# First norm of an attention layer by a quadratic form of its inputs, and q, k, v and the residual from 100 stacked bf16 rows

**Profile.** The page is one execution under the profiler, slowest core; times in us unless marked ns, Lnnn a source line. Parts: engine busy times, 40 slices in busy tenths (PEclk is TensorE's granted clock), DMA queues, the critical chain, the costliest instruction groups (busy, mean ns, idle before and its releaser), DMA issues. The chain is left out here.

```text
span 1137.4 us, 31156 instructions
## 1 busy us (share of the span) xinstructions
PE 1074.7 (94%) x10460; PEld 885.7 (78%) x10460; DVE 938.3 (82%) x2414; ACT 811.5 (71%) x1995; POOL 251.6 (22%) x465
## 2 busy tenths in 40 slices
PE   2799999999999999999999999968999999999997
PEld 1577787777777877877877877737888888888886
DVE  4678888888888888898888888736888888888887
ACT  4377777777777777777777777735777777777775
POOL 2234243334324233333324324100000000000000
PEclk9899999999999999999999999978999999999999
DMA  2222332322322332322232232110111111111111
GB/s 56 78 79 70 93 82 68 100 70 79 86 77 73 91 85 68 97 71 74 81 88 83 70 93 71 52 33 10 48 49 49 50 47 47 47 48 48 50 50 38
DMA packets 89382, 75.38 MB, mean 66 GB/s; under 512 B 42880, under 2 KB 81928, under 8 KB 89232
## 3 DMA queue, kind: packets, MB, share of 16 engines
q1 hardware_dynamic: 89232, 73.39, 23.2%
HBM read 40.08 MB, written 32.77 MB: 64 GB/s over the span
## 5 line engine op out<-in xcount | busy, mean ns | idle before, releaser
L542 DVE TENSOR_REDUCE mx<-ps_s 125x2 f32<-125x500 f32 x512 | 345.4, 676 | 90.3 <-PE ps_s L696 86.0
L427 ACT ACTIVATE pt<-ps_st 125x500 f32<-125x500 f32 x512 | 302.3, 592 | 29.0 <-PE ps_st L718 29.0
L914 ACT ACTIVATE hid<-ps_h,b_sel 128x250 f32<-128x250 f32 x512 | 198.1, 470 | 60.2 <-PE ps_h L1054 59.6
L716 PE MATMUL ps_st<-stacks 100*125 100x250 bf16 x1024 | 233.0, 280 | 5.3 <-ACT pt L427 0.3
L696 PE MATMUL ps_s<-stacks 96*125 96x250 bf16 x1024 | 196.4, 274 | 5.4 <-DVE mx L542 3.4
L718 PE MATMUL ps_st<-diag,identb 125*125 125x125 bf16 x1024 | 197.7, 219 | 0.0
L1054 PE MATMUL ps_h<-xt_all,ws 128*128 128x250 bf16 x1536 | 186.6, 271 | 0.0
L1064 PE MATMUL ps_e<-hid_h,ws 128*128 128x250 bf16 x1024 | 185.2, 270 | 0.4 <-DVE hid_l L987 0.4
L1054 PEld LDWEIGHTS ps_h<-xt_all,ws 128*128 x1536 | 149.8, 98 | 15.9 <-issue 0.2
L716 PEld LDWEIGHTS ps_st<-stacks 100*125 100x125 bf16 x1024 | 139.8, 137 | 27.6 <-ACT pt L427 20.9
L987 DVE TENSOR_TENSOR hid_l<-hid,hid_h 128x1000 bf16<-128x1000 f32 x128 | 153.7, 1201 | 4.4
(11 more groups left out here) (136 smaller groups left out, 1621.2 us busy)
## 6 DMA issues: line engine op xcount, KB each, us to landing
scratch<-parts SPq DMA_DIRECT2D x64, 250.0 KB, 3.2
stacks<-scratch SPq DMA_DIRECT2D x128, 125.0 KB, 2.7
stacks<-scratch SPq DMA_DIRECT2D x128, 62.5 KB, 2.8
h_rows<-h_all SPq DMA_DIRECT2D x64, 125.0 KB
h_ring<-h_rows SPq DMA_DIRECT2D x64, 125.0 KB
out_h<-out_sb SPq DMA_DIRECT2D x64, 125.0 KB
wf<-in_w SPq DMA_DIRECT2D x16, 256.0 KB, 3.8
x_raw<-in_x SPq DMA_DIRECT2D x16, 125.0 KB, 3.0
```

What stands on the lines that cost most here:

```text
L427: act.activation(pt[0:P, h, :, :].rearrange("p a t -> p (a t)"), ps_st[h % 2][0:P, 0:NT * T], ACT.Exp, scale=LAMBDA).then_inc(s_exp, 1)
L542: dve.tensor_reduce(mx[0:P, h * NT:(h + 1) * NT], ps_s[h % 2][0:P, 0:NT * T].rearrange("p (a t) -> p a t", a=NT), AX_X, ALU.max).then_inc( ...
L716: pe.matmul(dst, head(1, row, h, ROWS_ALL, t * P, P), head(0, row, h, ROWS_ALL, 0, T), start=True, stop=True)
L914: last = act.activation(hid[:, k, c, :], ps_h[2 * k + half][:, j * T:(j + 1) * T], ACT.Gelu, bias=b1_sel[:, c, k, b:b + 1])
```

**Starting point.**

| | us |
|---|---|
| median of 3 runs | 1139.57 (1139.33 to 1139.57) |
| the profiled execution / its span | 1139.23 / 1137.4 |
| busy over the span: TensorE, VectorE, ScalarE, GpSimd | 1074.7, 938.3, 811.5, 251.6 |
| 300 to 700 us, VectorE: statistics of the first norm (36 rows) | 17.5 |
| the same: aggregates of both norms; the two small steps behind them | 17.2; 12.4 and 11.8 |
| the same: residual addition; the differences; the sum of both averages | 14.9; 3.6; 3.7 |
| 300 to 700 us, ScalarE: norm 1; embedding out of PSUM; turned norm out of PSUM | 32.5; 13.4; 14.1 |
| 300 to 700 us, VectorE idle, waiting for the scores of TensorE | 42.5 |
| 300 to 700 us, TensorE idle, waiting for the normed attention output | 4.6 |
| landing of a transfer through memory (q and k parts out, their rows in) | 3.2, 2.7 |

**Task.**

```python
x_diff = concatenate([0, xt[:, 1:] - xt[:, :-1]], axis=1)
x_emb = einsum('btc,dc->btd', x_diff, W_ve) + b_ve
x_smooth = (ewma(x_emb) + flip(ewma(flip(x_emb)))) * 0.5      # alpha = 0.1, along t
h = einsum('btd,ed->bte', x_smooth, W_lin) + b_lin

n = (h - mean(h)) / sqrt(var(h) + 1e-5)                       # over the 128 features
q, k, v = split(einsum('bsh,oh->bso', n, w_qkv))              # 8 heads of 16
p = softmax(q @ k.T / 4 + bias)                               # bias: recency, from positions
h = h + einsum('bsh,oh->bso', p @ v, w_out) + b_out
h = h + ffn(norm(h))                                          # 8 experts, top 2, gelu
```

**Change tried.** The variance of a token's features is a quadratic form of its 32 smoothed channels, so it is computed from these for four rows at once: a product with a 128 x 128 matrix (`spread_x`, made at the start from the weights), a multiplication with the inputs, a product that adds up each row's 32 channels (`own`), a power, a copy that repeats the result over 32 channels and a transpose. The smoothed channels, times the reciprocal deviation, are split into two bf16 parts, written to memory and read back as 100 rows for each row of x: 32 channels of the first part, 32 of the second, 32 of the first again, and four rows of the reciprocal deviation for the constant term. The weights, folded with the embedding, the mean and the linear layer, stand in 100 rows likewise (`w_in`). q, k and v are bf16 products of these rows. The residual is a product of the same kind from the unnormed channels, added into the projection in PSUM; ScalarE copies the result to `h_all`. The embedding product, the row by row statistics, the norm and its transposes are gone. The differences and the sum of the averages are on GpSimd. The pipeline begins at iteration -3 instead of -4, and the preparation of weights and of the first group stands before it.

```diff
 # SyncE
+            def normed_out(group):
+                sp.wait_ge(s_xql, group + 1)
...
+                sp.dma_start(xq_dram[group % 2], xq[:]).then_inc(s_xqw, 16)
+            def normed_rows(group):
+                sp.wait_ge(s_xqw, 16 * (group + 1))
...
+                for n, part in enumerate((0, 1, 0)):
+                    sp.dma_start(to[n * C:(n + 1) * C], of[0, part]).then_inc(s_xqr[group % 2], 16)
+                sp.dma_start(to[ROWS_X:ROWS_X + 3], of[1, 0, 0:3]).then_inc(s_xqr[group % 2], 16)
+                sp.dma_start(to[ROWS_X + 3:ROWS_IN], of[1, 1, 0:1]).then_inc(s_xqr[group % 2], 16)
             def iteration(i):
...
+                if begins:
+                    normed_out(ahead.group)
                 if new.exists:
                     parts_out(new)
                 if nxt.exists:
                     max_rows(nxt)
+                if begins:
+                    normed_rows(ahead.group)
                 if new.exists:
                     stack(new)
 # GpSimd
+            def deviation_of_inputs(group):
...
+                pool.tensor_tensor(rs1[0:P, :], ve1[0:P, :], power[0:P, :], ALU.pow).then_inc(s_rp1, 1)
+            def normed_low(group):
+                pool.wait_ge(s_xqh, group + 1)
+                pool.tensor_tensor(xq[:, 1, :, :], xh[:], xq[:, 0, :, :], ALU.subtract).then_inc(s_xql, 1)
 # ScalarE
+            def rstd_wide(group):
...
+                act.copy(rs_wide[0:P, :, :].rearrange("p t (u c) -> p (t u) c", u=U), of).then_inc(s_rw, 1)
+            def normed_high(group):
...
+                act.copy(xq[:, 0, :, :], xh[:]).then_inc(s_xqh, 1)
+            def h2_out(row):
+                act.wait_ge(s_prj, row.count())
...
+                act.copy(h_all[0:P, row.u, :], ps_tail[0:P, 0:NT * D]).then_inc(s_h2, 1)
 # VectorE
+            def spread_terms(group):
+                dve.wait_ge(s_gx, group + 1)
...
+                dve.scalar_tensor_tensor(y_q[:], ps_in[:, 0:T], spread_g[:, 0:1], xs[:, 0, :], ALU.add,
+                                         ALU.mult).then_inc(s_y, 1)
+            def variance_out(group):
...
+                dve.tensor_scalar(ve1[0:P, :], ps_in[0:P, 2 * D:2 * D + NT * U], spread_0[0:P, 0:1], None,
+                                  ALU.add).then_inc(s_ve1, 1)
+            def normed_inputs(group):
...
+                dve.tensor_tensor(xh[:], xs[:], wide(ps_in[:, 0:T]), ALU.mult).then_inc(s_xh, 1)
-            def residual(row):
...
-                dve.tensor_tensor(h, ps_tail[0:P, 0:NT * D], h, ALU.add).then_inc(s_h2, 1)
 # TensorE
-            def embed(row):
...
-                    last = pe.matmul(ps_in[0:P, t * D:(t + 1) * D], x_sum[:, t * P:(t + 1) * P],
-                                     w_emb[:, row.u % U, :], start=True, stop=True)
-            def turn_norm1(row):
...
-                turn(ps_in, lambda t: xn1[0:P, t, :]).then_inc(s_x1t, 1)
+            def spread_product(group):
+                pe.wait_ge(s_smooth, group * 2 + 1)
...
+                pe.matmul(ps_in[:, 0:T], spread_x[:], xs[:, 0, :], start=True, stop=True).then_inc(s_gx, 1)
+            def variance(group):
+                pe.wait_ge(s_y, group + 1)
                 for t in range(NT):
...
+                    last = pe.matmul(ps_in[0:P, 2 * D + t * U:2 * D + (t + 1) * U], y_q[:, t * P:(t + 1) * P], own[:],
+                                     start=True, stop=True)
+            def turn_rstd(group, max_out):
+                pe.wait_ge(s_rw, group + 1)
...
+                turn(ps_in, lambda t: rs_wide[0:P, t, :]).then_inc(s_rb, 1)
             def qk(row):
...
-                    last = pe.matmul(ps_qk[:, a * T:(a + 1) * T], w_att[:, a, :], x1t[:], start=True, stop=True)
+                    last = pe.matmul(ps_qk[:, a * T:(a + 1) * T], w_in[0:ROWS_IN, a, :],
+                                     xq_rows[0:ROWS_IN, row.group % 2, row.u % U, :], start=True, stop=True)
             def project(row):
...
-                    last = pe.matmul(ps_tail[0:P, t * D:(t + 1) * D], ot[:, t * P:(t + 1) * P], w_att[:, 3, :],
-                                     start=True, stop=True)
+                    pe.matmul(dst, ot[:, t * P:(t + 1) * P], w_out[:], start=True, stop=False)
+                    last = pe.matmul(dst, xe_rows[0:ROWS_IN, row.group % 2, row.u % U, t * P:(t + 1) * P],
+                                     w_in[0:ROWS_IN, 3, :], start=False, stop=True)
             def iteration(i):
...
                     if h == 0 and new.exists:
                         qk(new)
+                    if h == 0 and begins:
+                        spread_product(ahead.group)
                     if h == 1 and old.exists:
                         weigh(old, 1)
-                    if h == 1 and emb.exists:
-                        embed(emb)
+                    if h == 1 and begins:
+                        variance(ahead.group)
...
-                    if h == 6 and emb.exists:
-                        turn_norm1(emb)
+                    if h == 5 and begins:
+                        turn_rstd(ahead.group, nxt if nxt.exists else None)
```

More of the change, by code:

```diff
@@ L68, in constants @@
     krows[ROW_M:ROW_M + 2] = -1
-    return np.ascontiguousarray(np.concatenate([ident, diag.reshape(D, -1), qrows, krows], axis=1))
+    m = np.arange(D)
+    same = np.equal.outer(m // C, m // C) / np.float32(D)
+    own = np.equal.outer(m // C, np.arange(U)).astype(np.float32)
+    parts = np.zeros((D, 4), np.float32)
+    parts[:2 * C, 0] = parts[[ROWS_X, ROWS_X + 3], 0] = 1
+    parts[2 * C:ROWS_X, 1] = parts[ROWS_X + 1, 1] = parts[ROWS_X + 2, 2] = 1
+    parts[ROWS_X:ROWS_X + 3, 3] = 1
+    tables = (ident, diag.reshape(D, -1), qrows, krows, same.astype(np.float32), own, parts)
+    return np.ascontiguousarray(np.concatenate(tables, axis=1))
 class Row:
@@ L112, in run_pipeline @@
 def run_pipeline(iteration):
-    for i in range(-4, B + 2):
+    for i in range(-3, B + 2):
         iteration(Row(0, 0).plus(i))
@@ L120, in dma_count, with begins_group @@
     return row.first * (16 * each // RING) + 16 * each * (row.u // RING + 1)
-def precedes_group(row, u):
-    return row.exists and row.u % U == u and (not row.static or row.group + 1 < B // U)
+def begins_group(row):
+    return row.exists and row.u % U == 0
 def attention_phase(nc, h_rows, ws, fills, biases, xt_all, sg_all, identf, attn_b_col, gate_b_row, consts, x, W_ve,
@@ L171, in attention_phase @@
         wrl = sb("wrl", [D, 1 + E], BF16)
-        power = sb("power", [D, NT])
+        power = sb("power", [D, NT * U])
         zero = sb("zero", [D, 1])
@@ L196, in attention_phase, with take @@
         spare = xt_all[:, B - 8:B, :, :].rearrange("p b a t -> p (b a t)").bitcast(F32)
-        const = spare[:, 0:D + NT * P + 2 * T]
+        const = spare[:, 0:2 * D + NT * P + 2 * T + U + 4]
         q_rows, k_rows = (const[:, D + NT * P + i * T:D + NT * P + (i + 1) * T] for i in range(2))
         at0 = D + NT * P + 2 * T
[L200 to L205, removed]
+        same = const[:, at0:at0 + D]
+        own_raw = const[:, at0 + D:at0 + D + U]
+        part_rows = [const[:, at0 + D + U + i:at0 + D + U + i + 1] for i in range(4)]
+        later = [spare[:, at0 + D + U + 4:], pt[:].rearrange("p h a t -> p (h a t)")]
+        def take(which, shape, dt=F32):
+            n = math.prod(shape)
+            words = n if dt is F32 else n // 2
+            here, later[which] = later[which][:, 0:words], later[which][:, words:]
+            here = here if dt is F32 else here.bitcast(dt)
+            return here.rearrange("p (a d) -> p a d", a=shape[0]) if len(shape) == 2 else here
+        w_linT, b_ve_wide, b_lin_row, b_out_row = (take(0, [D]) for _ in range(4))
+        w_qkv = take(0, [3 * D])
+        w_ve_wide = take(1, [D])
+        b_ve_col = sb("b_ve_col", [D, 1])
+        emb = take(1, [2, D])
+        emb_sum = sb("emb_sum", [D, 2])
+        emb_c, emb_t = take(1, [2, D]), take(1, [2, D])
+        w_raw, w_rest = take(1, [4, D]), take(1, [4, D])
+        w_part = [take(1, [4, D], BF16) for _ in range(3)]
+        w_two = [take(1, [4, D], BF16) for _ in range(2)]
         scratch = [nc.dram_tensor(f"scratch{i}", (4, D, T), BF16, kind="Internal").ap() for i in range(2)]
+        xq_dram = [nc.dram_tensor(f"xq_dram{i}", (D, 2, 2, T), BF16, kind="Internal").ap() for i in range(2)]
+        xe_dram = [nc.dram_tensor(f"xe_dram{i}", (D, 2, T), BF16, kind="Internal").ap() for i in range(2)]
         s_parts = [sem(f"parts_in_dram{i}") for i in range(RING)]
@@ L308, in load_expert @@
                              w2[e].rearrange("(c p) o -> p c o", p=D)).then_inc(s_wf, 16)
+            next_x(1)
+            normed_out(0)
+            normed_rows(0)
+            sp.wait_ge(s_keep, 3 + 2 * RING)
             def iteration(i):
-                emb, new, nxt, done = i.plus(4), i.plus(3), i.plus(1), i.plus(-2)
+                ahead, new, nxt, done = i.plus(4), i.plus(3), i.plus(1), i.plus(-2)
+                begins = begins_group(ahead) and ahead.group > 0
```

(206 more changed lines are left out.)

243 lines of the change are left out of this document (147 added, 96 removed).

**Effect.** Faster: a run takes 2.4% less time than it did.

The changed kernel takes 1111.69 us (median of 4 runs, 1110.36 to 1115.71) against 1139.57 us in the same rounds: ratio 0.976, 95% interval 0.9733 to 0.9787, 27.9 us faster. The forecast had been 73.6 us faster.

A forecast was written before the change was run, and what follows sets the result against it. The prediction took TensorE to set the attention phase's pace: 1.3 us saved in each of 64 rows, 83 us, less 9 us for a longer start, gave 1066 us, 8 in 10 between 1046 and 1090 us.

The forecast's parts named there:

- 9.3 us for a row without its share of the group's work: TensorE in attention: 1.9 us a row saved, residual gives back 0.12 us; with 0.25 us of group steps, about 9.55 us.
- the balance stays what it was, so most of the gain should be kept: Attention phase: TensorE at 9.55 us a row, VectorE 8.3, ScalarE 7.4, so TensorE still sets the pace.
- 0.25 us a row taken off for waits: Allowance for waits in the group's longer chain, which passes through four engines in the order of the heads.
- 1 us of work: Three new fp32 steps of a group on TensorE: about 1 us in four rows, 0.25 us a row.
- the full saving of 1.3 us: Gain in each of 64 attention rows after all deductions, 83 us together.
- The start by itself: First q and k product waits for weight products, variance and two transfers: 10 us later, 9 us with one iteration less.
- The rival that would have made the kernel slower: Group's chain and queue waits stall TensorE some 7 us a group, 6 us more in 16 groups: 1162 us; slower 0.05.

**Why the forecast of 1066 us was too low.**

The change makes the kernel faster because it takes fp32 work from TensorE, which was busy 98% of the time in the attention phase: where nothing waits, a row without its group's work fell from 11.05 us to 9.32 us. The forecast had 9.3 us for a row without its share of the group's work, so that step was right: 1.9 us of transposes, embedding and fp32 products out, 0.12 us of residual products in. The other engines were sized rightly too: forecast 8.3 us a row for VectorE and 7.4 us for ScalarE, measured 8.4 and 7.4 us (busy shares of 300 to 500 us, at 10.40 us a row).

The step that failed was "the balance stays what it was, so most of the gain should be kept", with 0.25 us a row taken off for waits. It compared the busy times of the engines, 9.55, 8.3 and 7.4 us, and took the longest for the pace. A loop that is no engine's was left out: scores of a row, their maximum on VectorE, behind it in VectorE's order the low part of the next row's q and k, then out to memory and back as a stack, then that row's scores. It took some 9.7 us in the old kernel, where TensorE needed 11.05 us and the loop was hidden. In the new one it took 9.5 to 10.7 us, median 9.8 us, where TensorE's own work is 9.32 us, and the first scores of about every second row waited for their stack, 0.84 us on average (15.1 us in 18 of some 35 rows). **The rows came at 10.40 us instead of the 9.8 us forecast, and the main cause of the missing gain is this transfer path: its loop and its queue, 28.8 of 46 us.** With the low part moved ahead of the maximum, nothing else, the changed kernel took 1095.4 instead of 1111.7 us (16.3 us), and with the move ahead of four small instructions alone, which leaves the maximum in the loop, 1097.9 us. The same move in the old kernel was worth nothing (ratio 0.9999, 0.999 to 1.0009), and moving the same instruction two heads later there cost 125 us: the loop had been little over 1 us from binding.

Second, the forecast had the added transfers only as a possible stall of the group, within its 1 us of waits a group, and not as a delay of other transfers. They share one queue with the stack: once in four rows five reads of the next group stand before it. Leaving the added transfers out, with the loop already cut, took the time from 1095.4 to 1082.8 us, 12.5 us. How much of the 28.8 us is the loop's and how much the queue's depends on the order in which they were taken out, because the largest waits, once a group, end the loop behind these reads.

The group's chain (the products, copies and powers that turn the smoothed channels into normed inputs) was sized rightly: forecast 1 us of work and 1 us of waits a group, 2 us; leaving it out of 14 groups as well, after the transfers, saved 29.6 us, 2.1 us a group.

What then remains of the 46 us (1082.8 against 1066) can be added up from the traces. The forecast gave all 64 rows the full saving of 1.3 us. Only the 57 distances from the seventh row on got shorter; from the first row's parts to the seventh's it was 61.6 us after and 62.1 us before, so seven rows gained next to nothing, about 9 us. What held them up was not tested; in the profiled executions TensorE's granted clock was 0.50 to 0.54, the lower level of 1.2 GHz, from 20 to 70 us of the changed kernel, against 0.77 to 1.00 before. In the steady stretch the rows without the two faults came at 9.9 us instead of 9.8, and the old ones at 11.05 instead of 11.1, some 8 us more.

The start by itself was sized about rightly: the seventh row's q and k leave for memory 10.6 us later than before, against 9 us forecast. The rival that would have made the kernel slower, stalls of 7 us a group, did not happen: chain and transfers together cost 42 us in 14 groups, 3.0 us a group.

**What to carry to other kernels.**

When an engine is busy 98% of the time, the next limit is not always the next busiest engine. Before counting a saving, follow one item once around through memory (here from the scores of one row to the scores of the next) and write down the length of that loop beside the busy times: the gain ends at the longest of them. An instruction that another engine or a transfer waits for should stand as early in its engine's order as its inputs allow, and added transfers are better issued behind those that a loop needs, or on a queue of their own; neither of the two was tried here, only leaving them out.

**What the runs showed of the hardware.**

The transfers through memory did not get slower with the load: the parts took 3.3 us to land and the stack's transfers 2.7 us after the change, against 3.2 and 2.7 us before, while the traffic rose from 82 to 106 GB/s in the window from 300 to 500 us. Two transfers in a row make up 6 us of the loop's 9.8 us. The Trainium skill, DMA: Bandwidth & Descriptors, section "Anatomy of one DMA — SWDGE (gpsimd) path", puts a fixed cost of about 2 us on a transfer, most of it waiting for the receipt of the last write; that section is about transfers issued from GpSimd. The trace agrees in size, though these were issued from SyncE; of the receipt it shows nothing.

Two of VectorE's small instructions took two to three times as long while GpSimd worked. In the changed kernel, VectorE's lines and GpSimd's:

```profile
439.21 0.38 DVE L743 CAST mxp<-mx 125x16 bf16<-125x16 f32 x1
439.62 0.53 DVE L745 TENSOR_TENSOR mxp<-mx,mxp 125x16 bf16<-125x16 f32 x1
```

```profile
438.42 1.14 POOL L457 TENSOR_TENSOR xq<-xh,xq 128x500 bf16<-128x500 f32 x1 [3.87 <-ACT xq L528]
439.51 0.61 POOL L463 TENSOR_TENSOR xe<-xs,zero 128x250 bf16<-128x250 f32 x1
```

Both take 0.17 us elsewhere. Here the cast ends at 439.59 and the subtraction at 440.15, within 0.03 us of the ends of GpSimd's two instructions (439.56 and 440.12). With the chain left out their means are 175 ns each, with it 227 and 265 ns. The Trainium skill, SBUF — State Buffer, section "SBUF: two separate sides", says that VectorE and GpSimd share a pair of ports as an exclusive lock, which a VectorE instruction takes in a two-port mode, or with two inputs in SBUF against a GpSimd instruction that reads SBUF, and that whoever comes second is blocked until the other's instruction ends. The trace agrees, to the ends; the subtraction has two inputs in SBUF, and whether the cast runs in a two-port mode no run here shows. In all it is 0.57 us in the group shown.

Some waits were followed by a lower clock. In the changed kernel TensorE waited 1.29 us for a stack until 323.40 us, and from about 325 to 331 us its granted clock was 0.50, the lower of its two levels (the column before the last two is the granted clock, 1.00 being 2.4 GHz):

```profile
310.00:320.00 10.00, 9.41 (x109) 7.57 (x108) 8.72 (x23) 7.74 (x20) 3.26 (x5) 1.00 0.36 95
320.00:330.00 10.00, 8.50 (x68) 6.51 (x71) 6.07 (x17) 5.38 (x13) 2.68 (x5) 0.73 0.34 94
330.00:340.00 10.00, 9.97 (x109) 7.57 (x105) 7.43 (x22) 6.86 (x18) 0.90 (x2) 0.93 0.29 83
```

That row took 12.81 us; those at the same place of the other groups took 9.7 to 11.2 us, except one of 12.80 us, which followed a wait of 1.62 us until 657.50 us and had the same clock behind it. Other waits of 1.11, 1.42 and again 1.62 us (until 408.01, 418.73 and 533.68 us) had no such stretch behind them, and no run here tells why.
